# Products of zeros on TensorE, removed from a two-layer transformer decoder

### What does this kernel compute?

```python
h = _layernorm(x, ln2_w, ln2_b)
q = (h @ q_w + q_b).reshape(B, T, H, HD).transpose(0, 2, 1, 3)
k = (enc @ k_w + k_b).reshape(B, S, H, HD).transpose(0, 2, 1, 3)
v = (enc @ v_w + v_b).reshape(B, S, H, HD).transpose(0, 2, 1, 3)
attn = jnp.einsum('bhtd,bhsd->bhts', q, k) * scale
attn = jax.nn.softmax(attn, axis=-1)
ca = jnp.einsum('bhts,bhsd->bhtd', attn, v).transpose(0, 2, 1, 3).reshape(B, T, C)
x = x + ca @ out_w + out_b
h = _layernorm(x, ln3_w, ln3_b)
h = jax.nn.gelu(h @ mlp1_w + mlp1_b, approximate=False)
x = x + h @ mlp2_w + mlp2_b
```

### Which lines change?

All calls of the helper are taken out, with the helper, its two constants, the tile of zeros, the GpSimd memset that fills it and TensorE's wait for that memset.

```diff
-LN_CLOCK, PAIR_CLOCK = 7, 2
...
-        idle = sb("idle", [128, 128])
...
-        def keep_clock_pe(pe, bank, times):
-
-            for _ in range(times):
-                pe.matmul(ps[:, bank, 0:128], idle[:, :], idle[:, :], start=True, stop=True)
...
         def project_cross1_pe(pe):
             residual_pe(pe, "ca1", 3, True)
-            keep_clock_pe(pe, 4, 1)
             pe.wait_ge(*upto("ca1.on", 2))
             pe.transpose(ps[:, 2, 0:128], heads1[:, :, :].rearrange("p h d -> p (h d)"), ident[:, :]
                          ).then_inc(sem("ca1.oT"), 1)
-            keep_clock_pe(pe, 4, 1)
             pe.wait_ge(*upto("ca1.aT", 1))
...
                 scores1_step_pe(pe, p)
-                if p == 0:
-                    keep_clock_pe(pe, VALUE_SUMS[0], PAIR_CLOCK)
                 maxima1_slot_pe(pe, slots_at(p)[0])
-                if p == 0:
-                    keep_clock_pe(pe, VALUE_SUMS[0], PAIR_CLOCK)
...
                 if k >= 4:
                     pe.wait_ge(*upto("ca0.qf", UNITS))
-                if k not in (1, 2, 3):
-                    keep_clock_pe(pe, 5, PAIR_CLOCK)
             shift_pe(pe, 0, 0)
-            keep_clock_pe(pe, 5, PAIR_CLOCK)
...
-                pool.memset(idle[:, :], 0.0).then_inc(sem("idle"), 1)
...
             pe.wait_ge(*upto("ln0.hT", 1))
-            pe.wait_ge(*upto("idle", 1))
             qk0_pe(pe)
...
             cross1_pe(pe)
-            keep_clock_pe(pe, 6, LN_CLOCK)
             ln_pe(pe, "ln5")
-            keep_clock_pe(pe, 6, 1)
             pe.wait_ge(*upto("ln5.hT", 1))
             ff_pe(pe, 1)
```

### What did one profiled run look like?

The page is one execution under the profiler, slowest core; times in us unless marked ns, Lnnn a source line. Parts: engine busy times, 40 slices in busy tenths (PEclk is TensorE's granted clock), DMA queues, the critical chain, the costliest instruction groups (busy, mean ns, idle before and its releaser), DMA issues.

```text
span 195.7 us, 4040 instructions; the slowest of 8 cores (194.6 to 195.7 us)
## 1 busy us (share of the span) xinstructions
PE 183.3 (94%) x1650; PEld 148.2 (76%) x1650; DVE 114.5 (58%) x217; ACT 113.6 (58%) x193; POOL 62.1 (32%) x83
## 2 busy tenths in 40 slices
PE   0898989899999999999999999999999999999994
PEld 0895977678788878987888779778668677668774
DVE  5049678877875747573222344665897894760051
ACT  3136385488778777667799367352222555556632
POOL 7804057994404422332245424322600000000010
PEclk9999999999999999999999999999999999999999
DMA  5999884000000000000000000000000000000000
GB/s 107 283 314 320 181 249 170 3 3 2 0 0 3 0 0 0 3 0 0 0 0 3 2 0 0 3 0 0 2 3 0 0 3 3 3 0 7 3 0 13
DMA packets 3602, 8.25 MB, mean 42 GB/s; under 512 B 800, under 2 KB 1312, under 8 KB 3584
## 3 DMA queue, kind: packets, MB, share of 16 engines
q1 hardware_dynamic: 3440, 7.93, 14.0%
q10 hardware_dynamic: 144, 0.07, 0.1%
HBM read 7.92 MB, written 0.07 MB: 41 GB/s over the span
## 4 chain that ended last, share of the span: by engine, by line
PE 82%; DVE 10%; issue 2%; ACT 1%; DMA 1%; POOL 1%; DVEq 0%; POOLq 0%
PE ps L1237 6%; PE ps L1105 6%; PE ps L704 5%; PE ps L636 5%; PE ps L629 5%; PE ps L697 5%; PE ps L699 5%; PE ps L630 5%; PE ps L698 5%; PE ps L548 4%; PE ps L357 3%; DVE pmax L568 3%; PE ps L1290 3%; PE ps L1328 2%; PE ps L774 2%
## 5 line engine op out<-in xcount | busy, mean ns | idle before, releaser
L677 POOL TENSOR_TENSOR p_lo<-pT,p_hi 125x448 fp32r<-125x448 f32 x20 | 23.8, 1191 | 40.9 <-ACT p_hi L673 40.9
L644 ACT ACTIVATE pT<-ps 125x448 f32<-125x448 f32 x48 | 26.1, 544 | 13.6 <-PE ps L636 12.6
L673 ACT CAST p_hi<-pT 125x448 fp32r<-125x448 f32 x48 | 27.2, 568 | 1.4
L575 DVE TENSOR_REDUCE pmax<-ps 128x1 f32<-128x500 f32 x30 | 19.9, 676 | 11.7 <-PE ps L548 11.6
L677 DVE TENSOR_TENSOR p_lo<-pT,p_hi 125x448 fp32r<-125x448 f32 x28 | 18.5, 659 | 12.3 <-ACT p_hi L673 11.9
L326 POOL TENSOR_TENSOR rstd<-mv,neg_half 128x1 f32<-128x1 f32 x6 | 3.4, 561 | 65.4 <-DVE mv L309 65.4
L666 ACT ACTIVATE pT<-ps 125x2016 f32<-125x2016 f32 x8 | 14.8, 1851 | 12.3 <-PE ps L1237 12.3
L1139 DVE TENSOR_REDUCE pmax<-ps 112x1 f32<-112x500 f32 x30 | 18.6, 672 | 4.7 <-PE ps L1105 4.5
L629 PE MATMUL ps<-q_lo,c_hi 96*125 96x448 f32 x48 | 18.2, 379 | 0.0
L697 PE MATMUL ps<-p_hi,cv_hi 125*97 125x448 f32 x48 | 17.7, 370 | 0.1
L636 PE MATMUL ps<-q_hi,c_hi 97*125 97x448 f32 x48 | 17.7, 369 | 0.0
(11 more groups left out here) (204 smaller groups left out, 365.1 us busy)
## 6 DMA issues: line engine op xcount, KB each, us to landing
ctxa<-in_ctx SPq DMA_DIRECT2D x2, 594.0 KB, 10.3
full<-in_full SPq DMA_DIRECT2D x1, 535.0 KB, 13.1
sa_wq<-in_sa_wq SPq DMA_DIRECT2D x2, 256.0 KB, 4.4
sa_wk<-in_sa_wk SPq DMA_DIRECT2D x1, 512.0 KB, 6.1
sa_wv<-in_sa_wv SPq DMA_DIRECT2D x1, 512.0 KB, 7.2
sa_wo<-in_sa_wo SPq DMA_DIRECT2D x1, 512.0 KB, 9.3
ca_wq<-in_ca_wq SPq DMA_DIRECT2D x1, 512.0 KB, 12.6
ca_wo<-in_ca_wo SPq DMA_DIRECT2D x1, 512.0 KB, 18.5
```

The lines of the kernel that those rows point to most:

```text
L644: act.activation(pT[g % DEPTH], ps[0:KP, 2 + g % 3, 0:HS], ACT.Exp, scale=scale).then_inc(sem(n + ".p"), 1)
L673: act.copy(p_hi[g % DEPTH][:, :], pT[g % DEPTH][:, :]).then_inc(sem("ca0.ph"), 1)
L677: eng.tensor_tensor(p_lo[g % DEPTH][:, :], pT[g % DEPTH][:, :], p_hi[g % DEPTH][:, :].bitcast(F32), ALU.subtract).then_inc(sem("ca0" + sig ...
```

### What were the times without the change?

| | before |
|---|---|
| median of 3 runs | 197.58 us (197.44 to 197.71) |
| the profiled execution | 197.46 us, span of its slowest core 195.7 us |
| spans of the 8 cores | 194.6 to 195.7 us |
| TensorE busy | 183.3 us, 94% |
| VectorE busy | 114.5 us, 58% |
| ScalarE busy | 113.6 us, 58% |
| GpSimd busy | 62.1 us, 32% |
| mean granted TensorE clock | 1.00 (0.999 on one core) |
| chain that ended last | TensorE 82%, VectorE 10% |
| products of zeros (L300) | 44 instructions, 30.8 to 190.5 us from the start |

### Faster or slower?

New time over old: 1.0166, so slower.

Without the products of zeros the kernel takes 200.72 us (median of 4 runs, 200.47 to 201.1), against 197.51 us before (median of 4, 197.42 to 197.71): a ratio of 1.0166, 95% interval 1.0150 to 1.0182, or 3.2 us more. The profiled execution took 201.1 us, its slowest core (core 1) 199.3 us.

What follows compares the result with a forecast made beforehand. TensorE was taken to bound most of the span (94% busy), VectorE the first maxima, a serial chain the end. A direct gain of 0.74 us (196.84 us) against about 1.5 us of slow pace gave 198.3 us, range 196.6 to 200.3.

Steps and rivals of the forecast that it cites:

- the likelier side: Whole kernel: slower by over 0.2% at chance 0.50, against 0.38 for faster and 0.12 for within 0.2%.
- the gap of the first layer: First layer, 37 to 39.5 us: shorter gap, but a slow pace there would hit TensorE-bound work, could cost 2 us more.
- the likeliest case: Likeliest single case, 198.3 us: TensorE slow after idling at the end, sixteen instructions costing about 1.5 us.
- The fall at the end: Last 3.4 us ahead of 191.10, pads gone: if TensorE is slow there, 16 x 0.09, about 1.5 us.
- The direct gain: Removed zeros' own time: 0.2 + 0.05 us in the first layer, 0.49 at 151.29; about 0.74 us, so 196.84 us.
- the zeros at the end cost nothing: Fourteen at 188.38 end before the normalized rows come; the transpose at 190.26 starts when it would without them: no gain.

### Why was the prediction wrong?

The prediction was 198.3 us, in a range of 196.6 to 200.3 us, with slower as the likelier side; the kernel took 200.72 us. The direction was right, the size wasn't.

**Main cause.** The products of zeros filled the time in which TensorE would have idled, and without them its granted clock falls from 1.00 to 0.50 (2.4 to 1.2 GHz) twice: at idle gaps of 1.26 and 0.49 us at 37 to 40 us of the span, for nearly 7 us of work for which TensorE is the bound, and at gaps of 0.38, 1.71 and 0.51 us around the last layer norm, for the last feed-forward. The first costs 2.53 us (first scores to the second unit's shift, 13.68 us to 16.21), the second 1.41 us (feed-forward to store, 2.63 us to 4.04). With the zeros put back in the first layer alone the kernel took 198.60 us and kept only the second fall; with those at the end alone it took 199.31 us and kept only the first.

**The step that failed** was to hold the gap of the first layer for too short to matter: "the gap at 37 to 39.5 us is shorter, but a slow pace there would fall into TensorE-bound work and could cost 2 us more". It was left out of the likeliest case, where it is the larger of the two costs. With it the prediction's own terms give 198.3 + 2 = 200.3 us, the upper end of its range, and the measured ones 197.51 - 0.63 + 2.53 + 1.41 = 200.8 us. So even that case was 0.4 us short of the 200.72 us, mostly because the fall cost 2.53 us and not 2. Nothing in the rows said how long a gap must be, and the text took the length of the gap for the measure of the risk; length was no guide to the price, which depends on what stands behind the gap.

**The fall at the end** was forecast rightly: a slow pace of sixteen feed-forward instructions, 16 x 0.09, about 1.5 us, from the pace at the start; it measured 1.41 us. The mechanism behind that pace was read from two rows of the kernel before (a transpose of 0.45 us, and products 0.24 us apart, after 5 us of idling). In the changed kernel the feed-forward products come 2.08/8 = 0.26 us apart with the clock granted at 0.53 (193 to 196 us), so the reading of a slow pace after idling holds. The prediction had left the clock aside, as the profile grants 1.00 at the start; at the end the clock is what is low.

The Trainium skill's "TensorE: Matmul & The Clock Gate", Part 1, says that half rate is the default state and that activity releases it; the first fall, which ended after nearly 7 us of steady work, agrees. Its section "Why this matters for your kernels" advises against idle gaps longer than any of these; here gaps of 1.26 and 0.49 us were enough on all eight cores of the changed kernel's profiled execution, and the measurement decides.

**The direct gain** was put at 0.74 us and is 0.63 us in the traces: 0.58 us for the zeros in the first step of the second layer's cross-attention (0.49 forecast, from VectorE's idle time) and 0.05 us for those of the first layer (0.25 forecast; the shift and the scores behind them waited for VectorE and ScalarE). Taking out the zeros of the second layer's cross-attention alone made the kernel 0.73 us faster, 197.61 to 196.88 us (ratio 0.9963, 0.9947 to 0.9979). That the zeros at the end cost nothing was right: a kernel that keeps them goes from the feed-forward to the store in 2.64 us, against 2.63 before, and no stretch ahead of it was shorter without them.

**A rival, that zeros anywhere help,** fell: with the first layer's eight moved from the gaps to the busy stretch ahead of them, the clock fell all the same and the kernel took 200.90 us, against 196.88 us with them in the gaps; in the traces of the slowest cores 1.85 us of the difference is the zeros' own time in the busy stretch, and 3.0 us the fall. Nor was the whole kernel's load the reason: from 60 to 190 us TensorE was 98% busy (127.79 of 130 us) with the clock granted at 1.00. The same page of the Trainium skill, Part 1, gives a third level, 13/16 of the full clock, for dense work on three or more cores of a die; no stretch read here shows it.

### What carries over to other kernels?

Before products that only keep TensorE busy are removed, look at what stands behind each gap that they fill: a gap of little more than 1 us can cost 2.5 us if TensorE-bound work follows it. Judge each group by itself: here two of them pay for themselves (2.4 to 2.5 us and 1.4 to 1.7 us), and the one in the second layer's cross-attention, where the clock stayed at 1.00 without it, cost 0.6 to 0.7 us. Of a mixed change, undo one place at a time; the sum hid a gain.

### What did the runs show of the hardware?

- The clock can fall some time after the gap. With the first layer's zeros moved ahead of its first maxima, TensorE worked at full pace again from 41.27 us on (products of 448 columns in 0.36 to 0.44 us), and fell only at about 42.5 us (granted clock 0.77 from 42 to 43 us); at 43.30 us such a product took 0.57 us. It then stayed low until about 49.4 us although TensorE was busy nearly all the time. A slow stretch must be traced back past the busy work in front of it.
- The moment differs from core to core of one execution. In the changed kernel core 5 fell at about 36.8 us, as its first gap of 1.28 us ended and ahead of its second (its shift, the products that take the maximum off, took 0.99 us instead of 0.63), and core 1 only at about 39.6 us, in the second. So the first gap, with the work ahead of it, was enough on core 5.
- The same gaps do not always have the same price, or any: in the kernel with zeros at the end only, one core of eight kept a mean clock of 1.000 in each of four executions. In its profiled execution that core had gaps of 1.26 and 0.49 us like the others, and from its first shift to its second took 14.79 us, against 15.97 to 17.35 on the other seven. What sets it is left open.
- The granted clock of the profile reads 1.00 for the first stretch of work in every kernel (5 to 12 us), though the pace there is the slow one: 0.24 us from one 128-column product to the next. That the clock was low there is inferred from the pace, not shown by the records. Read the distance of equal products as well as the clock.
